# Two fronts reordered, and unread products at eleven more places of a two-layer kernel on eight cores

**Trace summary.** How to read it: one execution, slowest core, us unless ns; L and a number is a source line. 1 busy time by engine, 2 the same in 40 slices (tenths; PEclk the granted TensorE clock), 3 DMA queues, 4 the chain that set the end, 5 groups by cost and what they waited for, 6 DMA issues and landing times. The chain is left out here.

```text
span 711.8 us, 14849 instructions; the slowest of 8 cores (704.8 to 711.8 us)
## 1 busy us (share of the span) xinstructions
PE 611.9 (86%) x5683; PEld 498.6 (70%) x5683; DVE 507.6 (71%) x1247; ACT 452.2 (64%) x1073; POOL 204.1 (29%) x263
## 2 busy tenths in 40 slices
PE   3997789999989969999999999799975748766896
PEld 2776668998886758787778778488853637544674
DVE  5598767877764977677887777772469982366895
ACT  2383467667642837888888888555467942334894
POOL 4185830202042951101110110554251010024640
PEclk9999999999998987999999999888877666758998
DMA  6400120000003902111110110000000001060122
GB/s 145 86 1 1 46 74 2 1 1 1 1 1 88 268 0 86 45 52 60 60 59 1 59 60 1 0 1 0 1 3 4 4 4 33 5 202 7 45 45 44
DMA packets 23382, 28.45 MB, mean 40 GB/s; under 512 B 3496, under 2 KB 17552, under 8 KB 22032
## 3 DMA queue, kind: packets, MB, share of 16 engines
q1 hardware_dynamic: 20496, 26.25, 13.1%
q10 hardware_dynamic: 2816, 1.25, 0.7%
HBM read 25.06 MB, written 2.44 MB: 39 GB/s over the span
## 5 line engine op out<-in xcount | busy, mean ns | idle before, releaser
L1465 DVE TENSOR_TENSOR ffn_hl<-ffn_hf,ffn_hh 128x512 fp32r<-128x512 f32 x160 | 121.8, 794 | 46.6 <-ACT ffn_hh L1580 44.7
L1574 ACT ACTIVATE ffn_hf<-psum,b1T 128x512 f32<-128x512 f32 x160 | 108.7, 687 | 29.1 <-PE psum L75 26.7
L1580 ACT ACTIVATE ffn_hh<-ffn_hf 128x512 fp32r<-128x512 f32 x160 | 95.5, 623 | 0.0
L75 PE MATMUL psum<-ffn_xh,ffn_w1h 128*128 128x512 f32 x152 | 62.7, 413 | 3.0 <-DVE ffn_hl L1465 2.0
L75 PE MATMUL psum<-ffn_xh,ffn_w1l 128*128 128x512 f32 x160 | 64.5, 403 | 0.0
L922 DVE TENSOR_TENSOR attn_pTl<-psum,attn_pTh 128x512 fp32r<-128x512 f32 x64 | 42.4, 684 | 29.2 <-ACT attn_pTh L1039 29.1
L75 PE MATMUL psum<-ffn_hh,ffn_w2l 128*128 128x512 f32 x160 | 63.1, 395 | 0.0
L75 PE MATMUL psum<-ffn_hh,ffn_w2h 128*128 128x512 f32 x152 | 60.9, 401 | 0.5 <-DVE ffn_hl L1465 0.5
L75 PE MATMUL psum<-ffn_xl,ffn_w1h 128*128 128x512 f32 x152 | 61.2, 403 | 0.0
L75 PE MATMUL psum<-ffn_hl,ffn_w2h 128*128 128x512 f32 x152 | 59.5, 391 | 0.0
L1039 ACT ACTIVATE attn_pTh<-psum 128x512 fp32r<-128x512 f32 x64 | 36.9, 600 | 31.8 <-PE psum L1115 31.3
(11 more groups left out here) (500 smaller groups left out, 1588.2 us busy)
## 6 DMA issues: line engine op xcount, KB each, us to landing
ffn_coef_rows<-coef_scratch SPq DMA_DIRECT2D x8, 1024.0 KB, 5.5
gd_expert_w<-in_L_ffn_w_dram SPq DMA_DIRECT2D x9, 256.0 KB, 7.1
expert_w<-in_L_ffn_w_dram SPq DMA_DIRECT2D x2, 1024.0 KB, 8.7
expert_w<-in_L_ffn_w_dram SPq DMA_DIRECT2D x8, 256.0 KB, 8.0
ffn_coef_rows<-coef_scratch SPq DMA_DIRECT2D x8, 256.0 KB, 3.9
tap_highs<-attn_tap_high SPq DMA_DIRECT2D x4, 256.0 KB, 2.5
tap_lows<-attn_tap_low SPq DMA_DIRECT2D x4, 256.0 KB, 2.9
taps_high<-tap_highs SPq DMA_DIRECT2D x1, 1024.0 KB, 9.9
```

The lines of the kernel that those rows point to most:

```text
L75: ins = pe_nc.tensor.matmul(out, a, b, start=(start and n == 0), stop=(stop and n == 2), skip_group_check=skip)
L1465: nc.vector.tensor_tensor(hl[:, n % 2, c, :], hf[:, c, :], hh[:, n % 2, c, :].bitcast(F32), ALU.subtract)\
L1574: nc.scalar.activation(hf[:, c, :], psum[:, HB[c], :], ACT.Relu, bias=W.b1T[:, e * FC + c:e * FC + c + 1]).then_inc(hf_ready, 1)
L1580: nc.scalar.activation(hh[:, n % 2, c, :], hf[:, c, :], ACT.Copy).then_inc(hh_ready, 1)
```

**Old kernel.**

| | before |
|---|---|
| time, median of 3 runs | 714.99 us |
| time of the profiled execution | 713.55 us |
| its span, slowest core (core 0) | 711.8 us |
| spans of the eight cores | 704.8 to 711.8 us |
| mean granted TensorE clock, core 0 | 0.898 |
| mean granted clock, cores 0 to 7 | 0.898, 0.891, 0.932, 0.923, 0.930, 0.931, 0.903, 0.904 |
| TensorE busy, share of the span | 611.9 us, 86% |
| VectorE busy | 507.6 us, 71% |
| ScalarE busy | 452.2 us, 64% |
| GpSimd busy | 204.1 us, 29% |

**Task.**

```python
x = x + 0.5 * L0_ffn(layernorm(x))    # top-1 of 8 experts, 128 -> 128, softmax router
x = x + L0_attn(layernorm(x))         # softmax attention over 2048 rows, one head of 128
x = x + 0.5 * L0_ffn(layernorm(x))
x = x + 0.5 * L1_ffn(layernorm(x))    # top-2 of 8 experts, 128 -> 512 -> relu -> 128
x = x + L1_attn(x)                    # gated delta rule: conv, decay, scan over the rows, gate, gelu
x = x + 0.5 * L1_ffn(layernorm(x))
# x is [2, 2048, 128] f32; the weights of both L0_ffn are the same, and of both L1_ffn

def L0_attn(x):
    q, k, v = x @ wq.T + bq, x @ wk.T + bk, x @ wv.T + bv
    return softmax(q @ k.T * scale) @ v

def L1_ffn(x):
    gate = softmax(x @ gate_w + gate_b)
    topv, topi = top_k(gate, 2)
    topv = topv / topv.sum(-1, keepdims=True)
    return sum(c[e] * (relu(x @ w1[e] + b1[e]) @ w2[e] + b2[e]) for e in range(8))  # c: topv at topi, else 0
```

**Modification.**

- Attention front: ScalarE makes the high part of the values straight from psum and VectorE the low part. The bias of the values is added to the rows of `X` by GpSimd instead (the weights of a softmax sum to one). GpSimd makes the low parts of the normalised rows of groups 2 and 3. The scores of the first tile's first chunk are issued after the projections of group 2, the other chunks as soon as their keys are there.
- First top-2 mixture: the front's transposes move to banks 4 and 5, and the first expert's products (`up(0, c)`, `up(1, 0)`) are issued between transposes and logits; ScalarE's and VectorE's parts of that work (`relu`, `part`, `low`) move ahead of the coefficients, the transpose of the coefficients behind the second step's start, and GpSimd makes the low parts of groups 2 and 3. The last mixture keeps the old order of its front.
- Unread products: three counts rise (6 to 9, 12 to 13, 12 to 15), and new ones are put into both fronts, into the first three tiles of the attention, the second top-1 mixture, the end of the first top-2 mixture, the delta inputs, the delta scan, the last turned rows and ahead of the last mixture's front.

```diff
+
+        pool.wait_ge(self.xT_ready, g + 1)
+        pool.wait_ge(self.high_ready, g + 1)
+        self.nc.gpsimd.tensor_tensor(self.xl[:, g, :], self.xT[:, g % 2, :], self.xh[:, g, :].bitcast(F32), ALU.subtract)\
+            .then_inc(self.late_ready, 1)
...
+    def vector_logits(self, dve, g):
+
+        dve.wait_ge(self.logits_ready, g + 1)
+        self.nc.vector.tensor_tensor(
+            self.lg[:, self.group_tiles(g), :],
+            self.psum[:, self.LOGITS[g % 2], 0:GT * E].rearrange("p (t e) -> p t e", e=E),
...
@@ -888,23 +903,27 @@
                     nc.vector.tensor_tensor(xl[:, par, :], psum[:, XB[par], :], xh[:, par, :].bitcast(F32),
                                             ALU.subtract).then_inc(low_ready, 1)
 
-                def project(g, par):
-
-                    dve.wait_ge(v_ready, g + 1)
-                    if g >= 2:
-
-                        dve.wait_ge(vl_ready, g - 1)
-                    nc.vector.tensor_tensor(v[:, par],
-                                            psum[:, VB[par], :].rearrange("p (t d) -> p t d", d=D),
-                                            W.bvb[:].unsqueeze(1).to_broadcast([P, GT, D]), ALU.add)\
-                        .then_inc(v_done, 1)
+                def low_values(g, par):
+
+                    dve.wait_ge(vh_ready, g + 1)
+                    rows = slice(g * GT, (g + 1) * GT)
+                    nc.vector.tensor_tensor(vl[:, rows, :], psum[:, VB[par], :].rearrange("p (t d) -> p t d", d=D),
+                                            vh[:, rows, :].bitcast(F32), ALU.subtract).then_inc(v_done, 1)
+
+                def rest(g, ready, high, low, bank, bias, done):
+
+                    dve.wait_ge(ready, g + 1)
                     cols = slice(g * GW, (g + 1) * GW)
-                    for ready, high, rest, bank, bias, done in ((kh_ready, kh, kl, KB, W.bk, kl_ready),
-                                                                (qh_ready, qh, ql, QB, W.bq, ql_ready)):
-                        dve.wait_ge(ready, g + 1)
-                        nc.vector.scalar_tensor_tensor(rest[:, cols], psum[:, bank[par], :], bias[:],
-                                                       high[:, cols].bitcast(F32), ALU.add, ALU.subtract)\
-                            .then_inc(done, 1)
+                    nc.vector.scalar_tensor_tensor(low[:, cols], psum[:, bank, :], bias[:],
+                                                   high[:, cols].bitcast(F32), ALU.add, ALU.subtract).then_inc(done, 1)
...
@@ -945,14 +964,20 @@
 
                 fr.vector_begin(dve, chain)
                 low(0, 0)
-                for g in range(GROUPS):
+                for g in range(3):
                     fr.vector_next(dve, chain, g + 2)
-                    if g + 1 < GROUPS:
-                        low(g + 1, (g + 1) % 2)
-                    project(g, g % 2)
-
-                for c in range(NC):
+                    if g == 0:
+                        low(1, 1)
+                    low_values(g, g % 2)
+                    low_keys(g, g % 2)
+                    low_queries(g, g % 2)
+                chunk_max(0, 0)
+                low_keys(3, 1)
+                for c in range(1, NC):
                     chunk_max(0, c)
+                low_values(3, 1)
+                low_queries(3, 1)
+                dve.wait_ge(biased, GROUPS)
                 for i in range(TILES):
                     more = i + 1 < TILES
...
@@ -983,13 +1008,17 @@
             @block.gpsimd
             def _(pool):
                 fr.gpsimd_rstd(pool)
+                for g in (2, 3):
+                    pool.wait_ge(high_ready, g + 1)
+                    pool.wait_ge(xT_ready, g + 1)
+                    pool.wait_ge(q_ready, g - 1)
+                    nc.gpsimd.tensor_tensor(xl[:, g % 2, :], xT[:, g % 2, :], xh[:, g % 2, :].bitcast(F32), ALU.subtract)\
+                        .then_inc(late_ready, 1)
+                pool.wait_ge(fr.xn_ready, GROUPS)
                 for g in range(GROUPS):
-                    rows = slice(g * GT, (g + 1) * GT)
-                    pool.wait_ge(v_done, g + 1)
-                    nc.gpsimd.tensor_copy(vh[:, rows, :], v[:, g % 2]).then_inc(vh_ready, 1)
-                    pool.wait_ge(vh_ready, g + 1)
-                    nc.gpsimd.tensor_tensor(vl[:, rows, :], v[:, g % 2], vh[:, rows, :].bitcast(F32), ALU.subtract)\
-                        .then_inc(vl_ready, 1)
+                    rows = X[:, g * GT:(g + 1) * GT, :]
+                    nc.gpsimd.tensor_tensor(rows, rows, W.bvb[:].unsqueeze(1).to_broadcast([P, GT, D]), ALU.add)\
+                        .then_inc(biased, 1)
...
@@ -1014,6 +1043,9 @@
                 def project(g, par):
 
                     cols = slice(g * GW, (g + 1) * GW)
+                    act.wait_ge(v_ready, g + 1)
+                    nc.scalar.activation(vh[:, g * GT:(g + 1) * GT, :].rearrange("p t d -> p (t d)"), psum[:, VB[par], :], ACT.Copy)\
+                        .then_inc(vh_ready, 1)
...
@@ -1090,7 +1122,10 @@
                         tok = slice(t * P, (t + 1) * P)
                         ins = nc.tensor.matmul(psum[:, VB[par], tok], xT[:, par, tok], W.wv[:], start=True, stop=True)
                     ins.then_inc(v_ready, 1)
-                    pe.wait_ge(low_ready, g + 1)
+                    if g < 2:
+                        pe.wait_ge(low_ready, g + 1)
+                    else:
+                        pe.wait_ge(late_ready, g - 1)
                     x = (xh[:, par, :], xl[:, par, :])
...
@@ -1144,6 +1177,10 @@
 
                     more = (lambda c: scores(i + 1, c)) if i + 1 < TILES else (lambda c: None)
                     some = (lambda n: weigh(i // 2 - 1, i % 2 * 2 + n)) if i >= 2 else (lambda n: None)
+                    if i in (0, 1):
+                        unread_products(nc, psum, 7, W, 8)
...
@@ -1165,16 +1202,23 @@
 
                 unread_products(nc, psum, 7, W, 14)
                 fr.tensor_transpose(pe, 0)
+                unread_products(nc, psum, 7, W, 4)
                 fr.tensor_transpose(pe, 1)
                 for g in range(GROUPS):
                     project(g, g % 2, first=(g < 2))
                     if g + 2 < GROUPS:
                         fr.tensor_transpose(pe, g + 2)
-
-                for done in (kl_ready, ql_ready, v_done):
+                    if g == 2:
+                        pe.wait_ge(kl_ready, 1)
+                        pe.wait_ge(ql_ready, 1)
+                        pe.wait_ge(high_ready, 3)
+                        scores(0, 0)
+                pe.wait_ge(high_ready, GROUPS)
+                for c in range(1, NC):
+                    pe.wait_ge(kl_ready, c + 1)
+                    scores(0, c)
+                for done in (ql_ready, v_done):
                     pe.wait_ge(done, GROUPS)
-                for c in range(NC):
-                    scores(0, c)
                 for i in range(TILES):
                     step(i)
...
@@ -1344,6 +1388,7 @@
                 top.tensor_logits(pe, LAST, 6)
                 experts(3)
                 pe.wait_ge(top.high_ready, GROUPS)
+                unread_products(nc, psum, 7, W, 3)
                 top.tensor_coef(pe, LAST, 7, 0)
                 experts(4)
...
@@ -1490,11 +1535,29 @@
                     nc.vector.tensor_tensor(x, psum[:, BACK[g], :].rearrange("p (t d) -> p t d", d=D), x, ALU.add)\
                         .then_inc(x_done, 1)
 
-                ro.vector_front(dve, chain)
+                if splits is None:
+
+                    ro.vector_begin(dve, chain)
+                    ro.vector_low(dve, 0)
+                    ro.vector_next(dve, chain, 2)
+                    ro.vector_low(dve, 1)
+                    ro.vector_logits(dve, 0)
+                    ro.vector_next(dve, chain, 3)
+                    ro.vector_logits(dve, 1)
+                    low(0, 0)
+                    low(0, 1)
+                    ro.vector_logits(dve, 2)
+                    low(0, 2)
+                    ro.vector_logits(dve, 3)
+                    low(0, 3)
+                    dve.wait_ge(ro.logits_used, G)
+                else:
+                    ro.vector_front(dve, chain)
                 ro.vector_best(chain)
                 ro.vector_second(dve, chain)
-                for c in range(FC):
-                    low(0, c)
+                if splits is not None:
+                    for c in range(FC):
+                        low(0, c)
                 for n in range(STEPS):
                     if n + 1 < STEPS:
                         for c in range(FC):
...
@@ -1639,18 +1737,42 @@
                     ins.then_inc(back_ready, 1)
 
                 if splits is None:
-                    unread_products(nc, psum, 7, W, 12)
-                ro.tensor_front(pe)
-                for c in range(FC):
-                    up(0, c)
-                for c in range(FC):
+                    unread_products(nc, psum, 7, W, 15)
+                    ro.tensor_transpose(pe, 0)
```

(140 more changed lines are left out.)

91 lines of the change are left out of this document (47 added, 44 removed).

**Effect.** Run time stayed within half a per cent, up by 0.39%.

The changed kernel takes 715.52 us (median of 20 runs), the kernel before 713.46 us in 20 runs beside them. The ratio is 1.0039, 95% interval 1.0025 to 1.0053: slower by about 2.8 us, where 703 us was forecast. Some executions of either kernel ran at 727 to 758 us with cores at a lower granted clock; they count in the two medians, but are left out of every ratio and of every mean over runs in this text.

A forecast was written before the change was run, and what follows sets the result against it. The prediction took the stages to run one after the other, so that what a front saves comes off the end. Its terms, 5 + 2 + 1.5 + 2.5 + 1 = 12 us, gave 703 us, 80% range 695 to 711 us.

The forecast's parts named there:

- The top-2 front: First top-2 mixture: early first-layer products fill TensorE's idle time among the logits; 5 us off, coefficients still ending at about 274 us.
- The attention: Attention front: earlier first scores take 2 us off; unread products in its first three tiles give back perhaps 1.5 us.
- The scan: Delta scan: about 59 unread products fit TensorE's idle time; 2.5 us credited, as VectorE and ScalarE share the path.
- The strongest way to the other side: Unread products ahead of released ones: 19 us cost against 7 gained, 727 us; slower by over 2% had chance 0.03.

**Why the prediction was wrong.**

It forecast 703 us, a gain of 12; the kernel became about 2.8 us slower (ratio 1.0039, 1.0025 to 1.0053).

**The main cause: GpSimd and VectorE hold each other in the front of the first top-2 mixture.** In the kernel before, GpSimd split the first expert's weights (made their low parts) only once all rows were normalised. The new order drops that rule. On core 1 a GpSimd split of 1.28 us started at 264.60 us, 0.2 us ahead of VectorE's normalising of the last group. That group took 2.88 us where it had taken 1.11. Two of its four short operations took 1,157 and 1,285 ns instead of 340: the first beside the split, the second beside GpSimd's low part of the third group, which the change had moved there from VectorE (266.26 us, 1.34 us long). TensorE then stood idle for 2.15 us, and its clock fell: 0.71 over the next 4 us, so that the last product among the router logits and the last logits ran at 1.2 GHz. The coefficients came 23.7 us after the front's start on this core and 25.4 on the median one, instead of 21.1. On the one core whose clock did not fall they came at 22.6, although its group was held as long. With nothing but that wait put back in the changed kernel, the group took 1.11 us, the coefficients came at 21.8, and the time fell by 4.4 us to 711.07 us, a ratio of 0.9978 (0.9961 to 0.9994) to the kernel before. That turns the loss into a small gain, but not into the one that was forecast.

The page "SBUF — State Buffer" of the Trainium skill, section "Who interferes with whom", says that the two engines share a pair of ports as an exclusive lock, and that for VectorE operations in a two-port mode, which `tensor_scalar` can enter, whichever issues first blocks the other for its whole instruction. The trace agrees: VectorE's group ended at 267.69 us, 0.09 after the GpSimd operation beside its last member, and no operation of the group took over 350 ns once the split started after it.

**The top-2 front, forecast at -5 us.** This is the step that failed. Its first half was right: the first products of the mixture started 7 us after the front's start instead of 16. Its second half said that the coefficients would still end at about 274 us and that their store and reload hold the third step, and yet it took 5 us of TensorE's time off the kernel. Two things were wrong in it. The coefficients came later: they started 21.1 us after the front before and 25.4 after, VectorE's wait for the reloaded rows grew from 2.11 to 4.05 us (core 1), and the start of the fifth step (a step is one expert on one group of rows) went from 41.9 to 45.3 us, +3.3 instead of -5. And the 5 us were not there to be had: with the wait put back, TensorE reached its first second-layer product 7.4 us earlier than in the kernel before and kept its full clock up to the coefficients on all eight cores, but the fifth step started at 41.8 us, a gain of 0.1. While the coefficients and their way through memory set the start of the third step, time saved on TensorE ahead of them becomes waiting: TensorE stood 2.59 us for the coefficients, VectorE 4.09 us for their rows. A smaller slip is in the count of the products that move among the logits: five times three are 15, not 13.

The new front also spread the cores: the fifth step started at 41.3 to 48.7 us, where all eight had been within 0.3 us of each other. The metric is the slowest core. Over 18 runs of the changed kernel it was on average 4.4 us above the median core (713.6 against 709.2), over 23 runs of the kernel before 2.2 us (710.4 against 708.2). All four kernels with the new front have 3.6 to 4.4 us, all with the old one 1.9 to 3.0. The traces show where a part of it arises. Between 276 and 292 us the granted clock of the kernel before was 1.00 on every core. In the changed kernel it was 1.00 on three cores, which reached the fifth step at 41.3 to 43.9 us, and 0.83 to 0.93 on five, which reached it at 45.1 to 48.7, after TensorE had stood idle for the late rows (3.02 us on core 1). No run separates that fall from the front. With this front alone on the kernel before, the time rose to 713.81 us, a ratio of 1.003 (1.0015 to 1.0045).

**The attention, forecast at -3.5 us.** The direction was right and the size too large: by the 20th chunk maximum (the fifth tile of rows) 1.4 us were gained. They were given back at the end of the attention, where nothing was changed: from the 64th and last maximum to the first row update of the next mixture it took 26.9 us instead of 25.4. Windows of core 1 before, and then after (us, busy us and count of TensorE, weight loads, VectorE, ScalarE, GpSimd, then the clock and DMA):

```profile
200.00:204.00 4.00, 2.01 (x17) 1.62 (x16) 2.84 (x11) 2.95 (x8) 2.39 (x4) 1.00 0.01 4
204.00:208.00 4.00, 4.00 (x36) 4.00 (x36) 1.29 (x5) 1.68 (x4) 2.01 (x3) 1.00 0.01 2
```

```profile
200.00:204.00 4.00, 2.02 (x17) 1.67 (x17) 3.62 (x15) 3.42 (x10) 1.10 (x2) 1.00 0.01 2
204.00:208.00 4.00, 4.00 (x23) 3.82 (x22) 1.88 (x6) 1.19 (x2) 3.30 (x5) 0.61 0.02 4
```

The thin stretch is the same, about 2.0 us busy in 4, but on this core the clock fell behind it only in the changed kernel. The kernel before can fall there too, as core 3 of the same execution shows; it took 26.9 us:

```profile
204.00:208.00 4.00, 4.00 (x25) 4.00 (x25) 1.51 (x5) 0.59 (x1) 2.14 (x3) 0.64 0.02 6
```

So it is a matter of how many cores are slow: 23 of 32 took over 26.5 us in the four profiles with the changed attention (medians 26.7 to 26.9), 5 of 32 in the four with the old one (medians 25.1 to 25.5). Why more of them are was not isolated.

**The scan, forecast at -2.5 us.** The prediction had the unread products fit into idle time of a stretch at a clock of 0.50 to 0.61. These were two windows; over the whole scan the mean clock was 0.65 to 0.79 on the eight cores of the kernel before. It did rise, to 0.84 to 0.90, and the scan took 115.2 us against 114.6. Alone on the kernel before, the 59 products made it 117.6 us and the kernel 716.91 us (ratio 1.0043, 1.0023 to 1.0064): eight of them ran 3.75 us at 1.2 GHz, and ScalarE waited 1.38 us for the product behind them. Yet taking them out of the changed kernel gave 717.4 us (ratio 1.0065, 1.0039 to 1.009). They cost in one surrounding and pay in the other, and the mean clock does not tell the two apart: without them the scan took 114.5 us at 0.73 to 0.79 in one kernel and 118.8 at 0.71 to 0.77 in the other. What makes the difference stays open.

**What was not foreseen.** The weights of an expert are now split as soon as each half is ready, and the steps that follow took 2.3 us less, the last mixture 0.9. Both gains show in every profiled kernel with the new mixture and in none with the old, and in the last mixture this is the only thing changed behind its front. The delta inputs took 2.1 us less in the two profiles; about 0.8 of that goes with the clock of 0.81 that four cores of the kernel before had there in that one execution, as the other four took 50.3 to 50.9 us. In these two profiles the gains add up to 1.4 + 2.3 + 2.1 + 0.9 = 6.7 us on the median core, and 3.3 us in the front, 1.5 at the attention's end and about 0.9 in the scan and the last front went against them. That leaves the median core 1.0 us ahead in the profiles, but over all runs it is 1.0 us behind (709.2 against 708.2), and the wider spread adds 2.1 us on the slowest core.

**The strongest way to the other side** was named as unread products ahead of released work, at 727 us. It exists, at 3 us for the 59 products of the scan, not at 19, and it was not the larger part. Its own sum was too low: TensorE ran 47 unread products before and 167 after, so 120 are new and not 90, and half of them at the 0.43 us that it used would be 26 us.

**The old top-2 front does not mend it.** With that front put back and all else changed the kernel took 715.26 us (ratio 1.0038, 1.0026 to 1.005): the 2.3 and 0.9 us went with it, and the scan took 116.6 us in its profile. Of the forms that were run, the new front pays only with the wait.

**What to carry to other kernels.**

When work is moved to an earlier place on GpSimd, look at what VectorE does in that microsecond: two operations of 1.3 us beside a chain of short ones on the path cost 4.4 us here, and one wait that lets the chain pass first gave it back. When products are issued early between the steps of a short chain (transposes, logits, coefficients), the chain's end decides, so read when the last link ends and who waits for it, not when the first product starts: here 7.4 us gained on TensorE ahead of that link were worth 0.1 us behind it. And on eight cores judge a change by the slowest one: a front that ends at a time of its own on each core costs its spread as well as its median, and a higher granted clock is no gain in itself.

**What the runs showed of the hardware.**

The eight cores do the same work in the delta inputs, yet half of them had another clock. Windows of the kernel before in the delta inputs, cores 0 and 4:

```profile
480.00:510.00 30.00, 28.92 (x139) 24.69 (x138) 8.96 (x22) 16.73 (x46) 11.05 (x12) 0.81 0.00 1
```

```profile
480.00:510.00 30.00, 26.36 (x147) 22.05 (x147) 11.66 (x37) 16.53 (x39) 8.45 (x10) 1.00 0.00 1
```
